# Attention and FFN block: value bias at the turned outputs, clears on GpSimd, batch 1's input work earlier, FFN loads behind the key copies

### Which function is being tuned?

```python
def attention(x):                                   # b, n, d
    qkv = x @ qkv_w.T + qkv_b
    q, k, v = heads(qkv)                            # 16 heads of 8
    q, k = rope(q), rope(k)
    attn = softmax(where(causal, -inf, q @ k.T * 8 ** -0.5))
    return merge(attn @ v) @ proj_w.T + proj_b

def ffn(x):
    h = silu(tlin(x, w1, s1)) * tlin(x, w2, s2)     # tlin(x, w, s) = (x @ w.T) * s
    h = gelu(tlin(h, h1, sh1))
    h = gelu(tlin(h, h2, sh2))
    return tlin(h, w3, s3)

x = x + layernorm(attention(layernorm(x)))
x = x + layernorm(ffn(layernorm(x)))
```

### Which lines change?

- The value third of the bias is no longer added to the values. Each softmax row sums to one, so it is added to the normalised, turned outputs, with the copy out of PSUM (ScalarE for batch 0, VectorE for batch 1). The matmul that spread the bias over the partitions is gone; the other two thirds are loaded as 128 equal rows.
- GpSimd clears batch 1's values and the third key slot, which ScalarE did.
- Batch 1's row statistics, its centring and its transposes, and the first of its four projections, come before step 0.
- The first multiplications of TensorE, which only keep it running, take zeros in place of ones; 14 in place of 6 before the input, 16 in place of 20 before the first queries, none in place of 8 before step 0.
- The four FFN weight pieces are issued one behind each of the first four units' key copies; batch 1's input is issued at once.
- The splits of batch 1 get one list of steps from 19 to 36, with VectorE's rest one step behind ScalarE's high part. Two sums over the weights move to steps 11 and 12.

```diff
-WARM_FIRST = 6
-WARM = {"q0": 20}
-WARM_LAST = 8
+WARM_FIRST = 14
+WARM = {"q0": 16}
...
-LOW_SUMS = (13, 20, 42, 47, 53, 58, 64, 69)
+LOW_SUMS = (11, 12, 20, 47, 53, 58, 64, 69)
...
-XN1_STEP, QKV1_STEPS = 6, (7, 8, 9, 10)
-HIGH0_STEPS = {2: 4, 3: 10}
-CLEAR_STEP = 11
-ROPE_STEPS = (14, 15, 21, 25)
-K_STEPS, Q_STEPS = (24, 26, 29, 32), (33, 34, 35, 37)
+QKV1_STEPS = (6, 7, 9)
+HIGH0_STEPS = {2: 4, 3: 8}
+ROPE_STEPS = (14, 15, 18, 23)
+SPLITS1 = {19: (0, 0), 22: (0, 1), 25: (1, 0), 27: (1, 1), 29: (1, 2), 31: (1, 3), 34: (0, 2), 36: (0, 3)}
+LOW_BEHIND = 1
...
-    at = {-1: ["bias", "xn0", "xm0"] + [f"qkv0{t}" for t in range(TILES)] + ["q0", "k0", "copy0"]}
+    at = {-1: ["xn0", "xm0"] + [f"qkv0{t}" for t in range(TILES)] + ["xn1", "q0", "k0", "copy0", "qkv10"]}
...
-            sp.dma_start(bias_row, qkv_b).then_inc(bias_in, 16)
-
-            sp.wait_ge(x_in_sem[0], 16 * 2)
             sp.dma_start(x_sb[:, 1], x_in[1]).then_inc(x_in_sem[1], 16)
-            for n in range(W_PIECES):
-                piece = slice(n * W_CUT, (n + 1) * W_CUT)
-                sp.dma_start(ffn_f32[:, piece], ffn_w[:, piece]).then_inc(w_in[n], 16)
...
+                if u <= W_PIECES:
+                    piece = slice((u - 1) * W_CUT, u * W_CUT)
+                    sp.dma_start(ffn_f32[:, piece], ffn_w[:, piece]).then_inc(w_in[u - 1], 16)
...
-                nc.gpsimd.tensor_tensor(v, v, qkvb[:, 2 * D:3 * D].rearrange("p (g j d) -> p g j d", g=GROUPS, j=PER),
...
+            inverse_root("in1")
+            for name in ("xn0", "xm0"):
+                pool.wait_ge(f_full[f_bank(name)], f_uses(name))
+            nc.gpsimd.tensor_tensor(xn[:], x_sb[:, 1], meanvar[:, :, 0:1].to_broadcast([P, TILES, D]),
+                                    ALU.subtract).then_inc(ln_done, 1)
+            nc.gpsimd.memset(v_sb[:, 1], 0.0).then_inc(v_cleared, 1)
...
-            for t in range(TILES):
-                v_bias(t)
+            nc.gpsimd.memset(alone_all[:, (KRING - 1) * PER * TOKENS:].bitcast(F32), 0.0).then_inc(last_cleared, 1)
...
                 if n == 0:
-                    clear_v(slice(half, TILES))
+                    leave("xn1")
+                    leave_v0(1)
+                    leave_v0(2)
...
-                if s == CLEAR_STEP:
-                    clear_keys(2)
...
+                    nc.scalar.activation(oT[:], banks[:, F_BANKS[b]], ACT.Identity, bias=v_bias[:]).then_inc(f_empty[b], 1)
...
+            dve.wait_ge(x_in_sem[1], 16)
+            row_stats(x_sb[:, 1], range(TILES))
             dve.wait_ge(ln_rstd, NORMS.index("in0") + 1)
+            norm_moments(NORMS.index("in1"))
...
-                for i, steps in ((1, K_STEPS), (0, Q_STEPS)):
-                    if s in steps:
-                        low_tile(i, steps.index(s))
+                if s - LOW_BEHIND in SPLITS1:
+                    low_tile(*SPLITS1[s - LOW_BEHIND])
...
-            nc.vector.tensor_copy(oT[:], banks[:, F_BANKS[f_bank("on1")]]).then_inc(f_empty[f_bank("on1")], 1)
+            nc.vector.tensor_scalar(oT[:], banks[:, F_BANKS[f_bank("on1")]], v_bias[:], None,
+                                    ALU.add).then_inc(f_empty[f_bank("on1")], 1)
```

More of the change, by code:

```diff
@@ L62 @@
 EARLY_BANKS = {"qkv00": BANK_E, "qkv01": BANK_E + 1, "qkv02": BANK_E + 2, "q0": BANK_S, "k0": BANK_S + 1,
-               "copy0": BANK_E, "xm0": BANK_S, "bias": BANK_S + 1, "xn1": BANK_E, "qkv10": BANK_E + 1, "qkv11": BANK_E + 2, "qkv12": BANK_E,
+               "copy0": BANK_E, "xm0": BANK_S, "xn1": BANK_S + 2, "qkv10": BANK_E + 1, "qkv11": BANK_E + 2, "qkv12": BANK_E,
                "qkv13": BANK_E + 1}
@@ L78 @@
 HIGH_STEPS = (33, 40, 51, 62)
-LOW_SUMS = (13, 20, 42, 47, 53, 58, 64, 69)
+LOW_SUMS = (11, 12, 20, 47, 53, 58, 64, 69)
 FIRST_HIGHS, FIRST_LOWS = 4, 4
 HIGHS0, ROPES0 = FIRST_HIGHS + 2 * (GROUPS - 1), GROUPS - 1
-XN1_STEP, QKV1_STEPS = 6, (7, 8, 9, 10)
-HIGH0_STEPS = {2: 4, 3: 10}
-CLEAR_STEP = 11
-ROPE_STEPS = (14, 15, 21, 25)
-K_STEPS, Q_STEPS = (24, 26, 29, 32), (33, 34, 35, 37)
+QKV1_STEPS = (6, 7, 9)
+HIGH0_STEPS = {2: 4, 3: 8}
+ROPE_STEPS = (14, 15, 18, 23)
+SPLITS1 = {19: (0, 0), 22: (0, 1), 25: (1, 0), 27: (1, 1), 29: (1, 2), 31: (1, 3), 34: (0, 2), 36: (0, 3)}
+SPLIT_ORDER = list(SPLITS1.values())
+KEYS_SPLIT = 1 + max(n for n, (i, _) in enumerate(SPLIT_ORDER) if i)
+LOW_BEHIND = 1
 GATE_BANKS = ((BANK_F, BANK_S + 2), (BANK_S, BANK_S + 1))
@@ L127, in side_work @@
             put(STEPS * u - 10, f"k{u}")
-    put(XN1_STEP, "xn1")
-    for t in range(TILES):
-        put(QKV1_STEPS[t], f"qkv1{t}")
+    for t in range(1, TILES):
+        put(QKV1_STEPS[t - 1], f"qkv1{t}")
     for step, name in ((ON0_STEP, "on0"), (PROJ0_STEP, "proj0"), (FLAG_STEP, "flag"), (XT0_STEP, "xt0")):
@@ L158, in f_uses, with build @@
     return sum(f_bank(other) == f_bank(name) for other in before) + more
-def build(nc, x_in, qkv_w, proj_w, qkv_b, proj_b, ffn_w, ffn_s, rope, out):
+def build(nc, x_in, qkv_w, proj_w, qk_b, v_b, proj_b, ffn_w, ffn_s, rope, out):
     ctx = ExitStack()
@@ L175, in build @@
         wproj = sb("wproj", [P, D])
-        qkvb = sb("qkvb", [P, 3 * D])
+        qkvb = sb("qkvb", [P, 2 * D])
         projb = sb("projb", [P, D])
@@ L212, in build @@
         oT_rows = sb("oT_rows", [P, TOKENS])
+        blank = oT_rows[:, 0:P]
         rden = sb("rden", [P, TILES, PAIR * PER])
@@ L226, in build @@
         scales = sb("scales", [P, 4 * KT + 1])
+        v_bias = sb("v_bias", [P, 1])
         half12 = sb("half12", [P, 2 * KT])
@@ L254, in build @@
         wqkv_in = sem("wqkv_in")
-        bias_in = sem("bias_in")
         consts_in = sem("consts_in")
         ones_made = sem("ones_made")
+        blank_made = sem("blank_made")
         x_centred = sem("x_centred")
         qk_left = sem("qk_left")
-        v_biased = sem("v_biased")
         lo_rest = sem("lo_rest")
@@ L266, in build @@
         alone_cleared = sem("alone_cleared")
+        last_cleared = sem("last_cleared")
         w_in = [sem(f"w_in{n}") for n in range(W_PIECES)]
@@ L353, in _ @@
             sp.dma_start(x_sb[:, 0, 0:half], x_in[0][:, 0:half]).then_inc(x_in_sem[0], 16)
-            sp.dma_start(bias_row, qkv_b).then_inc(bias_in, 16)
-            sp.wait_ge(x_in_sem[0], 16 * 2)
             sp.dma_start(x_sb[:, 1], x_in[1]).then_inc(x_in_sem[1], 16)
-            for n in range(W_PIECES):
-                piece = slice(n * W_CUT, (n + 1) * W_CUT)
-                sp.dma_start(ffn_f32[:, piece], ffn_w[:, piece]).then_inc(w_in[n], 16)
-            for dst, src in ((wproj, proj_w), (projb, proj_b)):
+            for dst, src in ((wproj, proj_w), (projb, proj_b), (v_bias, v_b)):
                 sp.dma_start(dst[:], src).then_inc(proj_in, 16)
@@ L368, in _ @@
                 if u < KRING:
-                    sp.wait_ge(alone_cleared, u)
+                    sp.wait_ge((alone_cleared, last_cleared)[u - 1], 1)
                 sp.wait_ge(f_empty[f_bank(name)], f_uses(name))
@@ L429, in rope_tile @@
                 pool.wait_ge(rope_pool, 4 * n)
-                v = v_sb[:, 1, t, :, 0:PER * ROWS].rearrange("p g (j r) -> p g j r", r=ROWS)[:, :, :, 0:HD]
-                nc.gpsimd.tensor_tensor(v, v, qkvb[:, 2 * D:3 * D].rearrange("p (g j d) -> p g j d", g=GROUPS, j=PER),
+                nc.gpsimd.tensor_tensor(qk[1][:, t], qk[1][:, t], qkvb[:].rearrange("p (a d) -> p a d", a=2),
                                         ALU.add).then_inc(bias_added, 1)
-                nc.gpsimd.tensor_tensor(qk[1][:, t], qk[1][:, t], qkvb[:, 0:2 * D].rearrange("p (a d) -> p a d", a=2),
-                                        ALU.add).then_inc(bias_added, 1)
-                pool.wait_ge(bias_added, 2 * (t + 1))
+                pool.wait_ge(bias_added, t + 1)
                 source, dst, part = (by_head(x) for x in (qk[1][:, t], rot[:, t], turned[:, 0]))
@@ L476, in low_rest @@
                                         ALU.subtract).then_inc(lo_rest, 1)
[L478 to L486, removed]
+            inverse_root("in1")
[4 more added lines that the diff above has]
+            nc.gpsimd.memset(v_sb[:, 1], 0.0).then_inc(v_cleared, 1)
+            pool.wait_ge(v_cleared, 1)
+            nc.gpsimd.memset(ones_col[:, 1], 1.0).then_inc(consts_made, 1)
+            pool.wait_ge(consts_in, 16 * 2)
             pool.wait_ge(rope_dve, 8)
@@ L491, in _ @@
             low_rest(0, 1)
[L493 to L498, removed]
             rope_group(3)
@@ L531, in _ @@
                 if s == PROJ0_STEP:
-                    pool.wait_ge(proj_in, 16 * 2)
+                    pool.wait_ge(proj_in, 16 * 3)
                     pool.wait_ge(f_empty[f_bank("proj0")], f_uses("proj0"))
@@ L565, in _ @@
         def _(pe):
-            pe.wait_ge(ones_made, 1)
+            pe.wait_ge(blank_made, 1)
             for _ in range(WARM_FIRST):
-                nc.tensor.matmul(bank_o[:, 0:P], all_ones[:], all_ones[:], start=True, stop=True)
+                nc.tensor.matmul(bank_o[:, 0:P], blank, blank, start=True, stop=True)
```

(55 more changed lines are left out.)

5 lines of the change are left out of this document (removed).

### What did one profiled run look like?

One profiled execution on the slowest core, in us unless ns is written; L12 is line 12 of the kernel. 1 busy time (PEld: TensorE's weight loads), 2 busy tenths in 40 slices (PEclk: granted clock), 3 DMA queues, 4 the chain that ended last, 5 costly groups with the idle time before them and its releaser, 6 DMA issues.

```text
span 165.5 us, 2893 instructions; the slowest of 8 cores (163.9 to 165.5 us)
## 1 busy us (share of the span) xinstructions
PE 147.1 (89%) x900; PEld 102.7 (62%) x900; DVE 123.5 (75%) x468; ACT 117.9 (71%) x244; POOL 77.1 (47%) x119
## 2 busy tenths in 40 slices
PE   7998984899889999999999997999999999999920
PEld 6477652785555676675574653475588767788910
DVE  5477979477997898897867977749569539467872
ACT  4757869678869989889797476585555497874810
POOL 7408996697970514233053953517662470302020
PEclk9999999659999999999999999999999999999996
DMA  4798020200207152523320000000000000000102
GB/s 124 215 298 281 5 69 0 63 2 0 63 4 207 33 178 63 169 54 80 116 63 2 4 0 0 0 0 4 0 0 0 0 0 4 0 2 0 63 4 67
DMA packets 4242, 9.26 MB, mean 56 GB/s; under 512 B 897, under 2 KB 2178, under 8 KB 4226
## 3 DMA queue, kind: packets, MB, share of 16 engines
q1 hardware_dynamic: 3218, 5.78, 12.3%
q0 software_dynamic: 576, 2.88, 5.6%
q10 hardware_dynamic: 432, 0.39, 0.9%
HBM read 6.69 MB, written 0.52 MB: 44 GB/s over the span
## 4 chain that ended last, share of the span: by engine, by line
PE 57%; DVE 16%; ACT 11%; issue 8%; POOL 4%; POOLq 1%; DVEq 0%; ACTq 0%
PE banks L681 11%; PE banks L719 8%; PE banks L697 8%; PE banks L752 7%; PE banks L753 6%; PE banks L581 5%; DVE banks L1266 5%; PE banks L617 3%; DVE work L1323 2%; PE banks L569 2%; DVE work L1320 2%; PE banks L575 1%; DVE qrows_all L1328 1%; POOL rstd L403 1%; ACT work L983 1%
## 5 line engine op out<-in xcount | busy, mean ns | idle before, releaser
L1266 DVE CUSTOM_DVE_ANT_0 banks<-banks,later 128x128 f32<-128x128 f32 (+3 forms) x128 | 59.5, 515 | 11.1 <-PE banks L681 10.7
L924 ACT ACTIVATE probs<-banks 128x512 f32<-128x512 f32 (+1 forms) x88 | 45.8, 561 | 6.9 <-PE banks L697 6.5
L681 PE MATMUL banks<-alone_all,qT_all 128*128 128x512 f32 (+1 forms) x88 | 40.6, 465 | 2.2 <-DVE rowmax L1266 1.9
L526 POOL TENSOR_SCALAR_AFFINE_SELECT probs<-probs 128x512 f32<-128x512 f32 x32 | 20.2, 637 | 36.9 <-ACT probs L924 36.8
L697 PE MATMUL banks<-qT_exp,alone_all 128*128 128x128 f32 (+3 forms) x128 | 35.6, 338 | 0.9 <-issue 0.7
L681 PEld LDWEIGHTS banks<-alone_all,qT_all 128*128 128x128 f32 x88 | 17.5, 200 | 18.5 <-DVE rowmax L1266 12.1
L697 PEld LDWEIGHTS banks<-qT_exp,alone_all 128*128 128x128 f32 x128 | 23.6, 202 | 4.4 <-issue 1.9
L719 PE MATMUL banks<-probs,v_sb 128*32 128x128 f32 (+3 forms) x256 | 22.2, 441 | 0.7 <-DVE o_tok L1294 0.4
L1266 DVE DVE_READ_ACCUMULATOR2_ANT rowmax<- 128x1 f32 x128 | 17.7, 138 | 0.0
L403 POOL TENSOR_TENSOR rstd<-veps,neg_half 128x4 f32<-128x4 f32 x6 | 6.5, 1078 | 22.0 <-DVE veps L1189 22.0
L753 PE MATMUL banks<-alone_all,w_hi 128*128 128x512 f32 (+1 forms) x48 | 16.3, 354 | 0.0
(11 more groups left out here) (145 smaller groups left out, 276.6 us busy)
## 6 DMA issues: line engine op xcount, KB each, us to landing
ffn_f<-ffn_w SPq DMA_DIRECT2D x4, 704.0 KB, 8.5
w_hi<-ffn_w POOLq DMA_DIRECT2D x4, 704.0 KB, 5.1
alone_all<-kT_flat SPq DMA_DIRECT2D x28, 64.0 KB, 2.0
out<-x_sb SPq DMA_DIRECT2D x4, 128.0 KB, 2.0
x_sb<-x SPq DMA_DIRECT2D x1, 256.0 KB, 3.0
wqkv<-qkv_w ACTq DMA_DIRECT2D x1, 192.0 KB, 2.9
x_sb<-x ACTq DMA_DIRECT2D x1, 128.0 KB, 2.2
x_sb<-x SPq DMA_DIRECT2D x1, 128.0 KB, 2.9
```

What stands on the lines that cost most here:

```text
L526: nc.gpsimd.affine_select(out=diag, in_=diag, compare_op=ALU.is_ge, fill=0.0, base=0, pattern=[[0, PER], [1, P]], channel_multiplier=-1).t ...
L681: nc.tensor.matmul(banks[:, BANK_S + n % SRING, 0:len(heads) * nk], qT_max[:, u % 2, qt * P:nk], kT[:, u % KRING, heads[0]:heads[-1] + 1, ...
L924: nc.scalar.activation(probs[:, kt, heads[0]:heads[-1] + 1, 0:nq], banks[:, BANK_E + n % ERING, 0:len(heads) * nq].rearrange("p (h n) -> p ...
L1266: last = nc.vector.tensor_tensor_reduce(score, score, later[:, (TILES - 1 - qt) * P:], 1.0, MASKED, ALU.add, ALU.max, rowmax[:, b, qt, hea ...
```

### How fast was the old version?

| | |
|---|---|
| median of 3 runs | 167.85 us |
| profiled execution, its time | 167.44 us |
| its span on the slowest core (1 of 8) | 165.5 us (cores 163.9 to 165.5) |
| TensorE matmul busy | 147.1 us, 89% |
| VectorE busy | 123.5 us, 75% |
| ScalarE busy | 117.9 us, 71% |
| GpSimd busy | 77.1 us, 47% |
| mean granted TensorE clock of the cores | 0.971 to 0.977 |

### What was predicted before the run?

VectorE and its waits were taken to set the order from the first row maximum to batch 1's first key splits; 1.0 + 1.5 + 1.5 + 1.0 - 1.0 = 4.0 us saved gives 163.9 us, 8 in 10 between 161.0 and 167.0.

### Faster or slower?

Run time stayed within half a per cent, up by 0.42%.

The changed kernel takes 168.5 us (median of 20 runs, 167.71 to 178.44), the kernel before 167.66 us (median of 20). The ratio is 1.0042, 95% interval 1.0029 to 1.0054: slower by 0.4%. The profiled execution took 168.62 us (before: 167.44), with a span of 166.8 us on core 2, and its cores end between 163.8 and 166.8 us, where they ended between 163.9 and 165.5.

A forecast was written before the change was run, and what follows sets the result against it.

The forecast's parts named there:

- I give back 1 us: Steps 11 and 12: ScalarE's first FFN weight sums wait for the load now issued behind the first key copies; 1 us lost.
- The strongest way to the other side: Load lands at its old 8.5 us, ScalarE waits some 4 us at step 11, low clock comes anyway; about 169 us.
- About 1.0 us back from the first stretch: First of three stretches from 16 to 38 us, VectorE busy 8.29 of 9.6 us: about 1.0 us regained.
- The four gains: Forecast savings: 1.0 us first stretch, 1.5 second, 1.5 third, 1.0 from VectorE's splits no longer directly following ScalarE's.
- 1.5 from the second and 1.5 from the third, if the clock stays up: Next two stretches to 38 us: 1.5 us back each, the third's if the gap gets short enough to keep the clock.
- About 1.0 us more: Splits of batch 1's keys: VectorE's no longer directly follow ScalarE's, 0.41 and 0.87 us in the chain; about 1.0 us gained.
- The opening hardly gains: Before the first maximum: the values' clear gives way to three emptyings of about equal length, and more matmuls stand first.

### Why was the prediction wrong?

The forecast was 163.9 us, 161.0 to 167.0; the kernel takes 168.5 us. The main cause is a wait that the change puts into ScalarE's order. At step 11 ScalarE sums over the first FFN piece, whose load now goes out behind the first key copies; the piece is not there, and ScalarE stood idle for 3.1 us (median of the cores, 2.3 to 4.9), with the emptying of the next unit's keys queued behind the sum. TensorE and VectorE stood with it. With the sums alone moved behind that emptying, the kernel took 165.07 us against 168.2 us before, ratio 0.9808; with the change as it is the ratio is 1.0042. So the wait, with the low clock behind it, costs 2.3%, some 3.9 us, and turns a gain of 1.9% into a loss of 0.4%.

Point by point:

- The step that failed is the last term of the sum, "I give back 1 us" for the late load. The wait was seen and mis-sized: 1.0 us was forecast, the idle time is 3.1 us in the median (3.9 us on the slowest core), and the kernel loses some 3.9 us end to end. The two times that it takes were not put side by side. The keys leave for their copies at 20.9 us on the slowest core, four copies take SyncE 3.14 us to issue, and the load lands some 5 us behind its issue at 24.2 us, so at 29.3 us; ScalarE is at step 11 at 25.5 us. That the landing would be shorter than the old 8.5 us was right (5.1 us); the late issue was named, but its time was not counted. Before the change the loads went out in the opening, the first from 4.1 us on, and ScalarE did not wait for the first of them: its first sum stood at step 13, behind the emptying.
- The strongest way to the other side, ScalarE waiting some 4 us at step 11, the bank full, the low clock all the same, about 169 us, is in the main what happened, and the forecast gave a slower kernel a chance of 0.10. (The measured 0.4% falls into its class "within 0.5%", with 0.08.) Its condition was a landing time of 8.5 us; the wait came with 5.1 us, because of the late issue.
- "About 1.0 us back from the first stretch": unit 0, from the first maximum to step 11, went from 9.4 to 8.8 us. Right in kind, 0.6 us in size.
- The four gains were also put too high in sum: 5.0 us were forecast, and with the wait gone the kernel gains about 3.1 us (168.2 to 165.07). One of them could not come out of the rows that it was read from: 1.5 us for the second stretch, in which VectorE was idle for only 0.8 us.
- "1.5 from the second and 1.5 from the third, if the clock stays up": from step 11 to step 22 the kernel before took 11.4 us, the changed one 12.8. With the sums late it took 9.0 us, so 2.4 of the 3.0 us are there once the wait is gone. The condition holds on most cores: at a gap of TensorE of 2.7 to 4.6 us, before and after the change, all eight cores show a granted clock of 0.5 (the lower of its two levels, 1.2 GHz) for 3.4 or 6.8 us; with late sums, where that gap is 0.45 us on every core, six of eight show none there. The gap's length alone doesn't decide it: in that run core 3 fell to 0.5 at 29.1 us with no gap above 0.45 us from 20 us on, and core 1, with one of 1.38 us, did not fall.
- "About 1.0 us more", since VectorE's splits no longer follow ScalarE's directly: from step 22 to step 44 the time fell from 21.9 to 20.7 us, 1.2 us. But the change also takes a sum of about 0.97 us out of this stretch, from step 42; with late sums, where it is back, the stretch took 21.2 us. So about 0.7 us may be the splits', and no run had them alone.
- "The opening hardly gains": the first maximum moved from 16.8 to 17.0 us. Two larger moves cancel behind that. The first projection starts 1.9 us later (8.6 us, 6.7 before), as it follows the first emptying of the input's transposes, since 28 first matmuls take 6.05 us and since the function table's load, 1.28 us, which stood ahead of an early clear before, at 2.2 us, now comes when that emptying wants to start. The Trainium skill, in "ScalarE: Activation LUTs", section "What ACT_TABLE_LOAD costs", gives about 1283 ns for it; the trace agrees (1.28 us). The projections behind it run faster, 2.85 us in place of 4.15 on the slowest core. With the table load run early, by a clear put ahead of that emptying, the first projection started at 7.75 us and the kernel took 0.9986 of the time before. So the load's late place may have its share in the small loss, but the traces account for only 0.2 us of this gain, as the first sum's wait grew to 3.8 us; the rest is open. With 6 first multiplications in place of 14 those projections took 5.49 us on the slowest core and the kernel 1.0147 of the time before, so the long string is not the loss.
- Not foreseen: the FFN's matmuls follow each other at 232 ns in place of 227 after the change. With the buffers put back to their old addresses, and no other edit, it is 227 ns again; over the 50 us of these matmuls that is 0.4 us. With the old addresses alone the kernel took 1.0037 of the time before, so this is not the loss.

One alternative was left: that ScalarE's order itself, sums ahead of the turns, was the loss. With the first piece alone loaded in the idle time of the DMA engines, and the sums where the change has them, the wait at step 11 is gone, the median core ends at 162.1 us as with late sums (165.4 with the change), and the ratio is 0.9923; what is missing to 0.981 is probably the same wait again, up to 2.2 us, at step 20 for the second piece, with the low clock that one core shows behind it. The other way out, the four loads at the very start, did away with the wait on every core but brought the first maximum to 21.8 us on the core that can be read; its one comparable execution took 170.98 us.

### What carries over to other kernels?

Before a load is moved behind something, write down when it can be issued (the event it follows, plus the queue's time for all that goes out before it), add the landing time, and set this against the time at which its first reader stands in its engine's order. The reader counts even where its result is wanted much later: an in-order engine that stops for a value nobody needs yet holds all that is queued behind it. With a spread between the cores' landings, it is the worst core's wait that counts.

### What did the runs show of the hardware that was not expected?

- Moving buffers by about 512 bytes in each partition changed the pace of the FFN's matmuls (512 columns, a sixth of them 256): 227 ns from one to the next, in the median, in the old layout, 232 ns in the new, the same on all eight cores, and 227 ns with the old layout put back. Which of the buffers matters was not tried.
- The same load of 704 KB, issued by the eight cores 22.6 to 24.2 us into their programs, took from 4.3 to 5.9 us to land. Cores with equal programs waited 2.3 to 4.9 us for it and ended up to 3 us apart, the two with the shortest waits first and the two with the longest last.
- TensorE's first matmuls, 128 columns, follow each other at 213 ns, on zeros as on ones, and later at 111 ns, half of that, while the granted clock of the stretch reads 1.00 throughout. With 28 of them the step halves inside the string on seven cores, at places that differ: after 14 steps on core 5, after 25 on core 2, not at all on core 3. So the input's transposes start between 5.9 and 7.2 us, where they started at 5.6 us on every core before.
- The length of a gap of TensorE did not tell by itself whether the granted clock falls. With the first sums moved behind the emptying it fell to 0.5 on core 3, whose longest gap from 20 us on was 0.45 us, and stayed at 1.00 on core 1, with a gap of 1.38 us. With the first piece alone loaded earlier it fell on core 4 behind a wait of ScalarE of 2.16 us, and not on core 2 behind one of 2.21 us.
